# Routing spread over attention, value bias moved, combine weights on SyncE's queue, first shared weights fetched during the last head pair

## The edit

- The routing chain is cut into single VectorE operations, of which one follows attention's multiplication in 12 of 16 steps from step 8 on. Its transposition and store follow at the end of attention. The tiles of the chain move to addresses of their own.
- The value bias is added as VectorE takes the value projection out of PSUM (before: a ScalarE copy there, and 16 additions of GpSimd to the accumulator).
- The combine weights go to the scratch tensor in bf16 and are read back by SyncE's queue in place of GpSimd's.
- The gate and up weights of blocks 0 and 1 are issued after 448 of the 512 attention steps, those of block 2 and the first down weights at the end of attention. Weight tiles move to addresses that allow it.
- In layer 0's loop three pairs of operations change places, one on each of TensorE, ScalarE and VectorE.

```diff
     scr_d = nc.dram_tensor("scr_d", [T], F32, kind="Internal")
     x1_d = nc.dram_tensor("x1_d", [T, C], F32, kind="Internal")
     erel_d = nc.dram_tensor("erel_d", [H * NREL], BF16, kind="Internal")
-    cmb_d = nc.dram_tensor("cmb_d", [E, T], F32, kind="Internal")
+    cmb_d = nc.dram_tensor("cmb_d", [E, T], BF16, kind="Internal")
     A = nc.alloc_sbuf_tensor
     ident_bf = A("c_idb", [128, 128], BF16)
...
     wqp = [bv_(188 + 4 * i, C).rearrange("p (c e) -> p c e", c=8) for i in range(2)]
     wkp = [bv_(190 + 4 * i, C).rearrange("p (c e) -> p c e", c=8) for i in range(2)]
     otmp = fv(196, 512)
-    selT = fv(197, 256)
+    selT = bv_(198, 256)
     spl = fv(202, 256)
     logit = qpT[:, :, 0:64].bitcast(F32)
-    sbp = fv(176, 256); s1 = fv(177, 256); s2 = fv(178, 256); s3 = fv(179, 256)
+    sbp = fv(198, 256); s1 = fv(199, 256); s2 = fv(200, 256)
     selp = spl
-    cb16 = fv(180, 16); g1 = fv(180.5, 64); g2 = fv(181, 64); g3 = fv(181.5, 64); ws = fv(182, 16)
+    cb16 = fv(201, 16); g1 = fv(201.25, 64); g2 = fv(201.5, 64); g3 = fv(201.75, 64); ws = fv(201.125, 16)
     hid = bv_(96, 8 * T).rearrange("p (k t) -> p k t", k=8)
-    wg = [bv_(128 + 4 * i, 2048).rearrange("p (c q) -> p c q", c=8) for i in range(3)]
-    wu = [bv_(140 + 4 * i, 2048).rearrange("p (c q) -> p c q", c=8) for i in range(3)]
-    wd = [bv_(152 + 16 * i, 8192).rearrange("p (k e) -> p k e", k=8) for i in range(2)]
-    cw = [bv_(184 + 4 * i, T) for i in range(2)]
-    sg = [bv_(192 + i, 512) for i in range(4)]
+    wg = [bv_(144.5 + 8 * i, 2048).rearrange("p (c q) -> p c q", c=8) for i in range(3)]
+    wu = [bv_(148.5 + 8 * i, 2048).rearrange("p (c q) -> p c q", c=8) for i in range(3)]
+    wd = [bv_(kb, 8192).rearrange("p (k e) -> p k e", k=8) for kb in (128, 168.5)]
+    cw = [bv_(184.5 + 4 * i, T) for i in range(2)]
+    sg = [bv_(192.5 + i, 512) for i in range(4)]
     wv_r = Hd["WvT"].ap().rearrange("(c p) e -> p c e", p=128)
     wblk_r = Hd["w_block"].ap().rearrange("(c p) e -> p c e", p=128)
...
         for t in range(NT):
             e.wait_ge(d_c3, 2 * t + 2)
             e.dma_start(out=x1_r[t], in_=xt[t % 3]).then_inc(x1_st[t % 3], 16)
+            if t == NT - 2:
+                e.wait_ge(g_c1, NT)
+                e.dma_start(out=bv1b, in_=rep("bv1")).then_inc(bv1_ld, 16)
             if t + 3 < NT:
                 e.wait_ge(a_xn, t + 1)
                 e.wait_ge(x1_st[t % 3], 16 * (t // 3 + 1))
                 e.dma_start(out=xt[t % 3], in_=x_r[t + 3]).then_inc(xt_ld[t % 3], 16)
-        e.wait_ge(a_xn, NT)
         for i in range(3):
             e.wait_ge(x1_st[i], 16 * (6 if i == 0 else 5))
+        e.wait_ge(g_xb, 2 * NT)
+        e.wait_ge(p_xt, 2 * NT)
         e.dma_start(out=cb16, in_=rep("corr_bias")).then_inc(cb_ld, 16)
-        e.wait_ge(p_xt, 2 * NT)
-        e.wait_ge(g_c1, NT)
-        e.dma_start(out=bv1b, in_=rep("bv1")).then_inc(bv1_ld, 16)
         e.wait_ge(rel_st, 16)
         ea = erel_d.ap()
         for hp in range(NP):
...
                 e.wait_ge(a_sig, 1)
                 for t in range(NT):
                     e.dma_start(out=yacc[:, t, :], in_=x1_r[t]).then_inc(ya_ld, 16)
-                e.wait_ge(d_st1, 1)
-                e.dma_start(out=cmb_d.ap().rearrange("(k e) (t p) -> (e t) k p", k=2, p=128),
-                            in_=selT.rearrange("q (k p) -> q k p", k=2)).then_inc(cm_st, 16)
+        e.wait_ge(d_st1, 1)
+        e.dma_start(out=cmb_d.ap().rearrange("(k e) (t p) -> (e t) k p", k=2, p=128),
+                    in_=selT.rearrange("q (k p) -> q k p", k=2)).then_inc(cm_st, 16)
+        e.wait_ge(cm_st, 16)
+        for x in range(E):
+            if x == 0:
+                e.wait_ge(d_ya, 32)
+            if x >= 2:
+                e.wait_ge(d_h, 8 * (x + 8 - 2 + 1))
+            e.dma_start(out=cw[x % 2], in_=bass.AP(cmb_d.ap().tensor, x * T, [[0, 128], [1, T]])).then_inc(cw_ld[x % 2], 16)
         for t in range(NT):
             e.wait_ge(d_dn, 2 * (5 * NT + t) + 2)
             e.dma_start(out=y_r[t], in_=yacc[:, t, :]).then_inc(y_st, 16)
...
             if hp == 1:
                 e.wait_ge(a_xn, NT)
                 e.wait_ge(p_lt, NT)
-                e.wait_ge(g_xb, 2 * NT)
+                e.wait_ge(d_v1, 32)
                 for i in range(3):
                     e.wait_ge(x1_st[i], 16 * (6 if i == 0 else 5))
             else:
                 e.wait_ge(p_kq, 8 * (hp - 1))
             e.dma_start(out=wkp[hp % 2], in_=wk1_r[hp]).then_inc(wk_ld[hp % 2], 16)
             e.dma_start(out=wqp[hp % 2], in_=wq1_r[hp]).then_inc(wq_ld[hp % 2], 16)
-            if hp == 1:
-                e.wait_ge(bv1_ld, 16)
-                e.wait_ge(ya_ld, 16 * NT)
-                for t in range(NT):
-                    e.tensor_tensor(yacc[:, t, :], yacc[:, t, :], bv1b, ALU.add).then_inc(g_yb, 1)
-
-        e.wait_ge(d_ya, 32)
+
+        e.wait_ge(d_bm, 64 * 7)
+        e.wait_ge(a_ex, 64 * 7)
         for D in range(ND):
             G, j = D // 4, D % 4
             x = D - 8
+            if D == 2:
+                e.wait_ge(a_ex, 512)
+                e.wait_ge(d_kq, 64)
             if D >= 3:
                 e.wait_ge(p_up, 8 * (D - 2))
             e.dma_start(out=wg[D % 3], in_=sgw_r[D] if D < 8 else gw_r[x]).then_inc(g_ld[D % 3], 16)
             e.dma_start(out=wu[D % 3], in_=suw_r[D] if D < 8 else uw_r[x]).then_inc(u_ld[D % 3], 16)
+            if D == 2:
+                e.wait_ge(d_bm, 512)
+                e.wait_ge(p_av, 512)
+                for i in range(2):
+                    e.dma_start(out=wd[0][:, 2 * i:2 * i + 2, :], in_=sdw_r[i]).then_inc(d_ld[i], 16)
+            if D == 4:
+                e.wait_ge(d_ya, 32)
             if G >= 2 and j == 0:
                 e.wait_ge(p_dn, 32 * (G - 1))
-            e.dma_start(out=wd[G % 2][:, 2 * j:2 * j + 2, :], in_=sdw_r[D] if D < 8 else dw_r[x]).then_inc(d_ld[D % 8], 16)
-            if D >= 6 and x + 2 < E:
-                if x + 2 < 2:
-                    e.wait_ge(cm_st, 16)
-                else:
-                    e.wait_ge(d_h, 8 * (D + 1))
-                e.dma_start(out=cw[x % 2], in_=bass.AP(cmb_d.ap().tensor, (x + 2) * T, [[0, 128], [1, T]])).then_inc(cw_ld[x % 2], 16)
+            if D >= 2:
+                e.dma_start(out=wd[G % 2][:, 2 * j:2 * j + 2, :], in_=sdw_r[D] if D < 8 else dw_r[x]).then_inc(d_ld[D % 8], 16)
     def pool_l0(e):
...
                 kv(t)
             if t >= 2:
                 xtr(t - 2, 1)
-            ctx(t, 2)
             if t < NT - 1:
                 kpn(t + 1)
+            ctx(t, 2)
             if t >= 2:
                 lg(t - 2)
         v1u(0)
...
         for i in range(8):
             for _ in kq(0, i):
                 pass
-        e.wait_ge(a_v1, 32)
-        e.wait_ge(d_sel, 1)
-        for j in range(2):
-            k = e.transpose(bank(0)[:, j * 128:(j + 1) * 128], selp[:, j * 128:(j + 1) * 128], ident_f32[:])
-        k.then_inc(p_st1, 1)
-        e.wait_ge(d_st1, 1)
+        e.wait_ge(d_v1, 32)
         qk(0)
         for s in range(512 + 2):
             hp = s // 64
...
                     next(fill)
             if s % 16 == 5 and s >= 16:
                 ot(s // 16 - 1)
+        e.wait_ge(d_sel, 1)
+        for j in range(2):
+            k = e.transpose(bank(6)[:, j * 128:(j + 1) * 128], selp[:, j * 128:(j + 1) * 128], ident_f32[:])
+        k.then_inc(p_st1, 1)
         ot(31)
     def pe_moe(e):
         e.wait_ge(a_ex, 512)
-        e.wait_ge(d_oe, 32)
-        e.wait_ge(d_ot, 32)
         for G in range(6):
             for k in range(8):
                 D = G * 4 + k // 2
...
                     e.wait_ge(u_ld[D % 3], 16 * (D // 3 + 1))
                 for tb in range(4):
                     i = (G * 8 + k) * 4 + tb
+                    if i == 2:
+                        e.wait_ge(d_oe, 32)
                     if i >= 3:
                         e.wait_ge(d_h, i - 2)
                     for which, w, done in ((0, wg[D % 3], p_ga), (1, wu[D % 3], p_up)):
...
                 e.wait_ge(d_h, 32 * G + 28 + t // 4 + 1)
                 for hf in range(2):
                     n = (G * NT + t) * 2 + hf
+                    if n == 0:
+                        e.wait_ge(d_st1, 1)
+                        e.wait_ge(d_ot, 32)
                     if n >= 2:
                         e.wait_ge(d_dn, n - 1)
                     for k in range(8):
...
         for i in range(192):
             G, k, tb = i // 32, (i // 4) % 8, i % 4
             e.wait_ge(p_ga, i + 1)
+            if i == 3:
+                e.wait_ge(d_ya, 32)
             if i >= 4:
                 e.wait_ge(d_h, i - 3)
             e.activation(sg[i % 4], bank(2 * (i % 3)), AF.Silu).then_inc(a_si, 1)
     def act_l0(e, a, prev):
-        v1h = v1.rearrange("p t (h w) -> p t h w", w=VW)
-
         def gelu(t, hf):
             n = 2 * t + hf
             e.wait_ge(p_ff, n + 1)
...
+            if t >= 2:
+                lg_ev(t - 2)
             if t >= 1:
```

(131 more changed lines are left out.)

## The computation

```python
# x: (8, 2048, 1024), core b computes x[b]
xn = layernorm(x)                                  # layer 0
x = x + linear_attention(xn) + capacity_ffn(xn)    # causal, in chunks of 128; gelu block on the top 75% of tokens
xn = layernorm(x)                                  # layer 1
q, k, v = heads(xn @ Wq + bq), heads(xn @ Wk + bk), heads(xn @ Wv + bv)   # 16 heads of 64
attn = softmax(q @ k.T / 8 + bias[rel_idx]) @ v
# routing: 16 experts in 4 groups
scores = sigmoid(xn @ router_w.T); sb = scores + correction_bias
# the 2 groups with the highest sum of their two best sb; of those the 4 best experts
w = scores[topk] / (sum(scores[topk]) + 1e-20)
combine[token, topk] = w                           # (tokens, 16)
shared = (silu(xn @ sg.T) * (xn @ su.T)) @ sd.T    # hidden 2048
for e in range(16):                                # hidden 256 each, computed for every token
    routed += (silu(xn @ gate[e]) * (xn @ up[e]) * combine[:, e]) @ down[e]
x = x + attn + shared + routed
```

## Baseline

| | us |
|---|---|
| median of 3 timed runs | 2508.09 (2502.64 to 2785.3) |
| the profiled execution | 2503.98 |
| its span (slowest core; the cores lie between 2486.9 and 2502.4) | 2502.4 |
| TensorE busy | 2075.4 (83%) |
| VectorE busy | 1134.4 (45%) |
| ScalarE busy | 837.2 (33%) |
| GpSimd busy | 238.0 (10%) |

### One profiled run, no edit

The page is one execution under the profiler, slowest core; times in us unless marked ns, Lnnn a source line. Parts: engine busy times, 40 slices in busy tenths (PEclk is TensorE's granted clock), DMA queues, the critical chain, the costliest instruction groups (busy, mean ns, idle before and its releaser), DMA issues.

```text
span 2502.4 us, 31812 instructions; the slowest of 8 cores (2486.9 to 2502.4 us)
## 1 busy us (share of the span) xinstructions
PE 2075.4 (83%) x10762; PEld 893.0 (36%) x10762; DVE 1134.4 (45%) x1916; ACT 837.2 (33%) x1022; POOL 238.0 (10%) x262
## 2 busy tenths in 40 slices
PE   0589778879369999999987999995797598779689
PEld 0244345544113333332223444442343243334234
DVE  4562456650577777777771131231232132223223
ACT  1125334433148888888881101100101000110110
POOL 1000133320060000000001000000000000000100
PEclk9999899999679999999998999997898899889889
DMA  7113422322132101110007323004222421231233
GB/s 179 45 34 48 72 68 69 96 58 59 56 118 45 42 1 42 42 42 34 1 1 101 51 34 59 1 1 67 34 34 34 64 38 25 44 45 23 41 52 135
DMA packets 99355, 127.38 MB, mean 51 GB/s; under 512 B 21888, under 2 KB 71680, under 8 KB 99072
## 3 DMA queue, kind: packets, MB, share of 16 engines
q0 software_dynamic: 82192, 63.19, 17.7%
q1 hardware_dynamic: 17008, 62.16, 7.0%
HBM read 171.47 MB, written 17.05 MB: 75 GB/s over the span
## 4 chain that ended last, share of the span: by engine, by line
PE 68%; ACT 8%; DVE 8%; DMA 8%; issue 5%; POOL 2%; SPq 1%; DVEq 0%; ACTq 0%; POOLq 0%
PE ps L801 28%; PE ps L813 13%; ACT arena L989 8%; PE ps L737 5%; DMA arena<-up_w 4%; PE ps L487 4%; PE ps L726 3%; PE ps L712 3%; PE ps L464 2%; PE ps L638 2%; DMA arena<-x 2%; PE ps L588 2%; PE ps L600 2%; DVE arena L1261 2%; DVE arena L1292 1%
## 5 line engine op out<-in xcount | busy, mean ns | idle before, releaser
L801 PE MATMUL ps<-arena 128*128 128x512 bf16 x3072 | 692.8, 390 | 162.4 <-DMA arena<-up_w 146.6
L989 ACT ACTIVATE arena<-ps 128x1024 bf16<-128x1024 f32 x512 | 510.0, 1027 | 122.0 <-PE ps L726 107.4
L801 PEld LDWEIGHTS ps<-arena 128*128 128x128 bf16 x3072 | 306.3, 100 | 547.7 <-issue 203.6
L879 ACT ACTIVATE arena<-ps 128x512 bf16<-128x512 f32 x192 | 114.8, 598 | 994.1 <-PE ps L801 994.1
L1292 DVE TENSOR_TENSOR arena<-arena 128x1024 bf16<-128x1024 bf16 x512 | 366.1, 732 | 140.3 <-ACT arena L989 139.1
L737 PE MATMUL ps<-arena 128*65 128x512 bf16 x1024 | 321.4, 396 | 60.3 <-DVE arena L1261 37.1
L813 PE MATMUL ps<-arena 128*128 128x512 bf16 x1536 | 332.5, 379 | 0.0
L1316 DVE TENSOR_TENSOR arena<-arena,ps 128x512 bf16<-128x512 bf16 x128 | 88.1, 688 | 462.0 <-PE ps L801 462.0
L1329 DVE TENSOR_TENSOR arena<-arena,ps 128x512 f32<-128x512 f32 x192 | 132.2, 688 | 197.3 <-PE ps L813 197.3
L813 PEld LDWEIGHTS ps<-arena 128*128 128x128 bf16 x1536 | 150.3, 98 | 181.2
L726 PE MATMUL ps<-arena 64*128 64x512 bf16 x1024 | 201.9, 391 | 11.4 <-DVE arena L1253 8.0
(11 more groups left out here) (143 smaller groups left out, 1508.4 us busy)
## 6 DMA issues: line engine op xcount, KB each, us to landing
arena<-x SPq DMA_DIRECT2D x32, 512.0 KB, 4.6
arena<-erel_d SPq DMA_DIRECT2D x16, 992.0 KB, 8.0
x_d<-arena SPq DMA_DIRECT2D x16, 512.0 KB, 2.8
arena<-x_d SPq DMA_DIRECT2D x16, 512.0 KB, 13.5
arena<-cmb_d POOLq DMA_DIRECT2D x16, 512.0 KB, 5.2
arena<-gate_w POOLq DMA_DIRECT2D x16, 512.0 KB, 7.6
arena<-up_w POOLq DMA_DIRECT2D x16, 512.0 KB, 9.4
arena<-down_w POOLq DMA_DIRECT2D x16, 512.0 KB, 11.0
```

The costliest lines, as they stand in the source:

```text
L801: m = e.matmul(bank(2 * (i % 3) + which), w[:, ci, (k % 2) * 128:(k % 2 + 1) * 128], xnT[:, ci, tb * 512:(tb + 1) * 512], start=(ci == 0), ...
L879: e.activation(sg[i % 4], bank(2 * (i % 3)), AF.Silu).then_inc(a_si, 1)
L989: e.activation(attn[s % 4], ps[:, (s % 2) * 1024:(s % 2) * 1024 + 1024], AF.Exp).then_inc(a_ex, 1)
```

## Forecast, written ahead of the run

The prediction took all stages in series to set the end, so it read TensorE's idle time stage by stage: 165 + 39 + 17 + 32 - 8 = 245, 2508 - 245 = 2263 us; it predicted 2260 us, range 2230 to 2292.

## On the chip

Change in run time: -10.1%.

The changed kernel takes 2253.24 us (median; before 2506.58 us in the same comparison), a ratio of 0.899, 95% interval 0.8972 to 0.9008. Its profiled span is 2252.4 us on the slowest core; the others lie between 2241.8 and 2252.1. One of its four timed runs took 2559.25 us, at a lower granted clock on every core, as one of the kernel before took 2785.3 us; ratio and interval rest on the other runs.

The account below looks back on a forecast made before the run.

Parts of the forecast that it names:

- That term: Experts: TensorE's waits for weights queued behind the combine weights on GpSimd, slow matmuls included; about 165 us comes back.
- Fetching the first shared weights early: Start of the feed-forward part: the first shared weights cost 15.76 us of wait and a slow start, 17 us.
- The routing chain off the path: Between first key matmuls and attention: 35.75 us of TensorE idle and some 3 of slower matmuls, 39 us gained.
- given back, 8 us: Attention: about 87 routing operations between its multiplications nearly fill VectorE; 8 us charged as loss.
- The term for GpSimd's additions, 32 us: Attention, 700 to 760 us: without GpSimd's accumulator additions ScalarE does 51 exponentials, not 24; 32 us gained.
- The forecast's way to a slower kernel: Experts: without pauses TensorE's clock drops to a mean of 0.8, ending at about 2510 us; within 2%: 0.02.
- layer 0's reordering: Layer 0's loop: its reordered operations count as nothing, plus or minus 10 us.

## Afterwards

### Why the prediction was right, and where its terms were not

The time was forecast at 2260 us (range 2230 to 2292) and measured at 2253.24. The forecast's terms add up to 245 us; the two profiled spans differ by 250.0.

**The main cause is one wait in GpSimd's instruction order.** Before, the transfer of the combine weights waited there for the current expert's last product, and the next expert's weights were issued behind it. Eleven times TensorE stood for 13 us on average (146.6 us in all), and the matmuls behind a wait ran at a low clock (granted 0.50 from 1702 to 1705 us, right after one; 27.2 us more in all for the same 3072 matmuls). 146.6 + 27.2 = 173.8 us, and the feed-forward stage became 173.7 us shorter. With the combine weights in bf16 and on SyncE's queue as the only change, the kernel before takes 2335.03 us, about 175 less; with them alone moved back to GpSimd's queue, the changed kernel takes 2442.48 us, although they stay bf16. So it is the order, not the width. The Trainium skill (DMA: Bandwidth & Descriptors, Anatomy of one DMA) says that "any semaphore wait happens on the issuing sequencer before dispatch"; the trace agrees, with 778.6 us in which GpSimd stood before 14 of the 16 combine-weight issues. The Trainium skill (DMA: Bandwidth & Descriptors, Issuing engines are not separate DMA queues) also says that issuing from several engines saves only the sequencer's time to start a transfer. By that alone the move would be worth, as an estimate from the trace's issue times, at most 16 x 0.59 = 9 us; the measurement decides, and it gave 173.7, because the wait stood on the issuing sequencer as well.

**That term was forecast at 165 us and is 173.7.** The prediction compared a window of the expert stretch with the pace of the matmuls before it (0.217 us each from 1328.5 to 1600 us), found 169 us lost and rounded down. That stretch begins at the lower clock itself (granted 0.67 from 1328.6 to 1333.6 us); by the undisturbed pace of the changed kernel (986.61 us for 4572 matmuls, 0.216 each) the same window lost about 173 us.

**Fetching the first shared weights early was forecast at 17 us, for the idle time and a slow start behind it.** The gap closed (16.2 to 0.3 us, 15.8 gained). The slow start did not go: the first 10 us of the feed-forward part have a mean granted clock of 0.83 before and after.

**The routing chain off the path: forecast 39, measured 39.0 us** between the value projection and attention's first product (54.0 to 15.0). With the chain put back ahead of attention the kernel takes 2289.36 us, 36.1 more.

**The step that failed: "given back, 8 us" for routing operations between attention's multiplications.** Filling VectorE to 103.65 of 120 us slowed nothing: ScalarE did 101.35 us of exponentials in that window, and 100.39 in the kernel without the spread chain, where VectorE had 90.19 us of work. Over all of attention the kernel without the spread chain is 4.4 us shorter; that difference lies in the first 44.5 us, most of it at the wait described next, so the chain cost 0 to 4.4 us. Something else cost about 8 us: the first addition into the accumulator waits for all 16 tiles of its load, though it touches four, TensorE stands 4.6 us at 673 us and runs slower after it. With four tiles on a semaphore of their own the kernel takes 2245.54 us, 7.7 less. That the forecast for attention came out near is in part luck: an unseen loss took the place of an imagined one.

**The term for GpSimd's additions, 32 us, was mis-sized.** All the loss between 700 and 760 us was put down to them. With a pass of 16 such additions put back, the changed kernel takes 2271.68 us: 18.4 us, not 32. That pass took GpSimd 35.16 us, the old one 41.76, so the old one may have cost more. An estimate from the stages: attention became 20.5 us shorter, and the routing operations that came into it cost 0 to 4.4 us, so the additions were worth some 20 to 25 us. The change keeps the wait for the accumulator's load (7.7 us), and that is most or all of the rest of the 32. Attention as a whole, forecast 32 - 8 = 24 us shorter, became 20.5 us shorter.

**The forecast's way to a slower kernel did not come:** it was a lower granted clock once the pauses are gone, and TensorE was granted 1.00 over 990 us of matmuls without a pause.

Not settled by a run of its own: layer 0's reordering, forecast as 0, plus or minus 10, where the stretch up to the value projection's end changed by 1.1 us.

### What to carry to other kernels

A transfer that must wait for late data delays everything behind it in its issuer's program order, so loads that could run ahead belong on another queue or ahead of it; look for a DMA group whose issuer idles long before it and whose followers land just after TensorE goes idle. Price a wait by its length and by the matmuls at the lower clock behind it (here 27.2 us on top of 146.6). Work moved between another engine's operations is priced by what the stage loses, not by how full that engine gets: here VectorE got 13.5 us more to do in 120 us, and ScalarE lost no exponential. A consumer of a load in many parts should wait for its own part only (7.7 us here).

### What the runs showed of the hardware that was not expected

- Landing times differ by core within one program: for the same up weights a median of 9.6 us on core 2 and 11.7 on core 0 of the kernel with the combine weights moved back, 10.1 and 12.8 us on cores 2 and 7 of the changed kernel. Where TensorE waits for them, the core with the late landings sets the time (2438.8 against 2411.0 us); where loads run ahead, even 12.8 us costs nothing.
- Beside GpSimd's additions (1.9 to 2.4 us each) VectorE's operations on two SBUF operands stretched to about their length whatever their own size: a routing operation over 32 columns took 1.88 us (the whole kind takes 0.16 to 0.42 us without them), and multiplications 2.4 in place of 0.69 us. The Trainium skill (SBUF — State Buffer, SBUF: two separate sides) describes the pair of ports that VectorE and GpSimd share as an exclusive lock held for a whole instruction; the trace agrees.
